# Attention and expert block: last ten steps reordered, lead-in rebuilt, first loads reissued in order of need

**Profile.** One profiled execution on the slowest core, in us unless ns is written; L12 is line 12 of the kernel. 1 busy time (PEld: TensorE's weight loads), 2 busy tenths in 40 slices (PEclk: granted clock), 3 DMA queues, 4 the chain that ended last, 5 costly groups with the idle time before them and its releaser, 6 DMA issues.

```text
span 645.0 us, 11220 instructions
## 1 busy us (share of the span) xinstructions
PE 623.3 (97%) x3704; PEld 548.6 (85%) x3704; DVE 480.6 (75%) x906; ACT 419.5 (65%) x956; POOL 477.2 (74%) x396
## 2 busy tenths in 40 slices
PE   6889999999999999999999999999999999999786
PEld 6567888898988989898898989889898988988776
DVE  6658677875887778786778758877787867887774
ACT  4656676766767666767767667676667677675640
POOL 2495869867897878868698678978778786976641
PEclk8899999999999999999999999999999999999999
DMA  8311011102011021100121020110211000000000
GB/s 268 131 67 34 34 49 67 34 1 67 17 66 34 2 77 37 69 2 34 50 66 33 1 67 17 67 33 2 74 37 71 1 2 18 1 1 1 9 26 33
DMA packets 23192, 27.31 MB, mean 42 GB/s; under 512 B 1888, under 2 KB 16736, under 8 KB 23136
## 3 DMA queue, kind: packets, MB, share of 16 engines
q1 hardware_dynamic: 23136, 26.60, 12.2%
HBM read 25.55 MB, written 1.05 MB: 41 GB/s over the span
## 4 chain that ended last, share of the span: by engine, by line
PE 82%; DVE 7%; issue 4%; ACT 4%; POOL 1%; DMA 1%; SPq 1%; POOLq 0%; DVEq 0%; ACTq 0%
PE h_ps L599 13%; PE h_ps L601 12%; PE h_ps L600 12%; PE part_ps L509 12%; PE wo_ps L572 6%; PE y_ps L627 6%; PE o_ps L559 6%; PE h_ps L627 6%; PE s_ps L524 2%; PE s_ps L523 2%; PE s_ps L522 2%; PE pt_ps L546 2%; DMA w_raw<-in_L_ffn_w 1%; PE pt_ps L533 1%; POOL w_lo L1206 1%
## 5 line engine op out<-in xcount | busy, mean ns | idle before, releaser
L1102 DVE SCALAR_TENSOR_TENSOR unit_sb<-unit_sb,h_ps 128x512 f32<-128x512 f32 x128 | 87.5, 684 | 95.2 <-ACT unit_sb L815 95.1
L1253 POOL TENSOR_TENSOR h_lo<-unit_sb,h_hi 128x512 fp32r<-128x512 f32 x64 | 87.1, 1361 | 46.1 <-ACT h_hi L822 46.1
L822 ACT CAST h_hi<-unit_sb 128x512 fp32r<-128x512 f32 x128 | 79.7, 623 | 61.1 <-DVE unit_sb L1102 59.6
L1245 POOL TENSOR_TENSOR pt_lo<-pt,pt_hi 128x512 fp32r<-128x512 f32 (+1 forms) x64 | 81.9, 1280 | 30.3 <-ACT pt_hi L794 30.3
L599 PE MATMUL h_ps<-h_hi,w_hi 128*128 128x512 f32 x256 | 101.3, 396 | 2.6 <-POOL w_lo L1206 2.6
L786 ACT ACTIVATE st<-st,low 128x128 f32<-128x128 f32 x128 | 50.4, 396 | 77.9 <-DVE low L1033 77.9
L601 PE MATMUL h_ps<-h_hi,w_lo 128*128 128x512 f32 x256 | 100.2, 391 | 0.0
L600 PE MATMUL h_ps<-h_lo,w_hi 128*128 128x512 f32 x256 | 100.2, 391 | 0.0
L815 ACT ACTIVATE unit_sb<-h_ps 128x512 f32<-128x512 f32 x128 | 76.1, 595 | 31.6 <-PE h_ps L601 30.2
L1206 POOL TENSOR_TENSOR w_lo<-w_raw,w_hi 128x512 fp32r<-128x512 f32 x64 | 95.7, 1510 | 1.3 <-ACT w_hi L705 0.8
L1221 POOL TENSOR_TENSOR rot_sin<-swapped,sin_sb 128x512 f32<-128x512 f32 x48 | 62.8, 1308 | 36.1 <-ACT swapped L752 36.1
(11 more groups left out here) (146 smaller groups left out, 1898.1 us busy)
## 6 DMA issues: line engine op xcount, KB each, us to landing
w_raw<-in_L_ffn_w SPq DMA_DIRECT2D x16, 512.0 KB, 3.3
w_raw<-in_L_ffn_w SPq DMA_DIRECT2D x8, 1024.0 KB, 5.0
wa_raw<-in_L_attn_W_pack SPq DMA_DIRECT2D x16, 128.0 KB, 2.5
wa_raw<-in_L_attn_W_pack SPq DMA_DIRECT2D x8, 256.0 KB, 2.7
wo_raw<-in_L_attn_W_o SPq DMA_DIRECT2D x8, 256.0 KB, 2.6
acc<-in_L_attn_hidden SPq DMA_DIRECT2D x4, 256.0 KB, 4.5
out<-acc SPq DMA_DIRECT2D x8, 128.0 KB, 1.7
cos_sb<-in_cos SPq DMA_DIRECT2D x1, 512.0 KB, 6.0
```

The costliest lines, as they stand in the source:

```text
L822: nc.scalar.copy(halves_of(layer)[0][:, c, :], unit_sb[:, c % 2, :]).then_inc(hhi_done, 1)
L1102: nc.vector.scalar_tensor_tensor(unit_sb[:, c % 2, :], unit_sb[:, c % 2, :], 1.0, h_ps[c % 2][:, :], ALU.add, ALU.mult).then_inc(silu_done, 1)
L1245: nc.gpsimd.tensor_tensor(pt_lo[:, cols], pt[:, cols], pt_hi[:, cols].bitcast(F32), ALU.subtract).then_inc(ptlo_done, 1)
L1253: nc.gpsimd.tensor_tensor(lo[:, c, :], unit_sb[:, c % 2, :], hi[:, c, :].bitcast(F32), ALU.subtract).then_inc(hlo_done[0], 1)
```

**Timings so far.**

| | before |
|---|---|
| median of 3 runs | 647.12 us (645.65 to 648.17) |
| profiled execution | 647.13 us, span 645.0 us |
| TensorE busy | 623.3 us, 97% of the span |
| VectorE, ScalarE, GpSimd busy | 480.6, 419.5, 477.2 us |
| chain that ended last | PE 82%, DVE 7%, issue 4%, ACT 4%, POOL 1%, DMA 1% |

**Computes.**

```python
xn = layernorm(x)                                  # x: (1, 1024, 256), eps 1e-5
qkv = xn @ W_pack                                  # 16 query heads, 8 key and 8 value heads of 128
q, k = rope(q), rope(k)
k, v = causal_conv2(k, conv_k), causal_conv2(v, conv_v)   # w0 * previous token + w1 * token
p = softmax(mask(q @ k.T / sqrt(128)))             # causal, window of 128 tokens
attn = (p @ v) @ W_o
gates = normalised top 4 of softmax(xn @ router_w) # 8 experts
h1 = silu(xn @ w1[e]); h2 = silu(h1 @ w2[e])       # 256 -> 512 -> 512, all experts on all tokens
ffn = sum_e gates[:, e] * (h2 @ w3[e])             # 512 -> 256
return x + attn + ffn
```

**Change tried.** Lead-in: SyncE issues all first loads in another order, the identity right behind half of x and the first key weights, cos and sin in two halves with semaphores of their own, w2 of expert 0 no longer behind the transposes (the normalised x now lives in `rot` and `st`, not in `w2_raw`). The variance chain has two vector operations less. `transpose_x` goes tile by tile; the second half of x is normalised, transposed and split inside step 2 of the lead-in. 15 warm-up matmuls stand before the first transposes and 7 behind them, where 22 stood before them. The first two row blocks of the first w2 are split wholly by GpSimd in step 2. Everywhere, `attend`, `project_out` and output tile 0 of a quarter take all terms of the high halves first and wait for the low ones only then. In the last ten steps pieces move to other slots and steps, and the low half of the last two probability tiles is made by VectorE. The diff, cut to its core:

```diff
-WARM_UP = 22
+WARM_UP = 15
+BRIDGE = 7
...
         TAIL = {55: [None, None, ("y", LAST, 0), ("y", LAST, 1)],
-                56: [None, None, ("y", LAST, 2), None],
+                56: [None, None, None, ("y", LAST, 2)],
                 57: [None, None, ("y", LAST, 3), None],
-                58: [None, None, ("h", 2, LAST, 1, 0), None],
+                58: [("h", 2, LAST, 1, 0), None, None, None],
                 59: [None, None, ("h", 2, LAST, 1, 1), None],
                 60: [None, None, ("h", 2, LAST, 1, 2), None],
                 61: [None, None, ("h", 2, LAST, 1, 3), None],
-                62: [None, None, ("y", LAST, 4), None],
-                63: [None, None, ("y", LAST, 5), ("y", LAST, 6)],
+                62: [None, None, ("y", LAST, 4), ("y", LAST, 5)],
+                63: [None, None, ("y", LAST, 6), None],
                 64: [None, None, ("y", LAST, 7), None]}
+        LAST_PROBS = UNITS - 2
...
-            for n in range(X_LOADS):
-                ts = slice(n * TILES // X_LOADS, (n + 1) * TILES // X_LOADS)
-                sp.dma_start(acc[:, ts, :], x_v[:, ts, :]).then_inc(x_in[n], 16)
-            load_group(0)
-            load_expert(w1_raw, w1_v, 0, w1_in)
+            load_rows(sp, 0)
+            load_rows(sp, 1)
+            sp.dma_start(wa_raw[:, :, slot_cols(K_SLOT)],
+                         pack_v[:, :, HEADS * P:(HEADS + 1) * P]).then_inc(first_key_in, 16)
             sp.dma_start(ident[:, :], ident_c).then_inc(ident_in, 16)
+            sp.dma_start(w1_raw[:, :, :], w1_v[0]).then_inc(w1_in, 16)
+            load_rows(sp, 2)
+            load_rows(sp, 3)
+            load_turns(0)
+            sp.dma_start(wa_raw[:, :, Q0_SLOT * P:V_SLOT * P], pack_v[:, :, 0:GROUP * P]).then_inc(wa_in, 16)
...
+            load_expert(w2_raw, w2_v, 0, w2_in)
+            load_turns(1)
...
             load_expert(w3_raw, w3_v, 0, w3_in)
             load_wo(0)
-            sp.wait_ge(xt_mm, HALVES * KC)
-            load_expert(w2_raw, w2_v, 0, w2_in)
...
             def transpose_x(half):
 
-                pe.wait_ge(xn_done, (half + 1) * TILES // 2)
-                for k in range(KC):
-                    for t in range(TILES // 2):
+                for t in range(TILES // 2):
+                    pe.wait_ge(xn_done, half * TILES // 2 + t + 1)
+                    for k in range(KC):
...
             def attend(g, i, u):
-                wait(pe, ptlo_done, u + 1)
+                wait(pe, pthi_done, u + 1)
...
-                terms = [(a, b, kt) for kt in ((0, 1) if i else (1,))
-                         for a, b in ((v_hi, pt_hi), (v_hi, pt_lo), (v_lo, pt_hi))]
+                tiles = (0, 1) if i else (1,)
+                terms = [(a, pt_hi, kt) for kt in tiles for a in (v_hi, v_lo)] + [(v_hi, pt_lo, kt) for kt in tiles]
                 for n, (a, b, kt) in enumerate(terms):
+                    if n == 2 * len(tiles):
+                        wait(pe, ptlo_done, u + 1)
...
             def project_out(g, i, u):
-                wait(pe, olo_done, u + 1)
+                wait(pe, ohi_done, u + 1)
...
+                    if n == 2 * GROUP:
+                        wait(pe, olo_done, u + 1)
...
             def output(e, tile):
+                if t == 0:
+                    terms = [(h2_hi, b, k) for k in range(IC) for b in (w3_hi, w3_lo)]
+                    terms += [(h2_lo, w3_hi, k) for k in range(IC)]
...
-                    if t == 0 and n % 3 == 0:
+                    if t == 0 and n < 2 * IC and n % 2 == 0:
+                        wait(pe, hhi_done, 2 * quarter_no + IC + k + 1)
+                    if t == 0 and n >= 2 * IC:
                         wait(pe, hlo_done[k % 2], quarter_no + IC // 2 + k // 2 + 1)
...
-                if lead_in(g) and i == 1:
+                if lead_in(g) and i == 2:
                     transpose_x(1)
...
+            keep_warm(WARM_UP)
             pe.wait_ge(ident_in, 16)
             transpose_x(0)
+            keep_warm(BRIDGE)
             steps(pe, step)
...
+            def low_probs(i, u):                     # on VectorE
+                wait(dve, pthi_done, u + 1)
+                nc.vector.tensor_tensor(pt_lo[:, :], pt[:, :], pt_hi[:, :].bitcast(F32),
+                                        ALU.subtract).then_inc(ptlo_done, 1)
...
+            def first_weights(k):                    # on GpSimd
+
+                pool.wait_ge(w2_in, 16)
+                nc.gpsimd.tensor_copy(w2_hi[:, k, :], w2_raw[:, k, :]).then_inc(w2first_done, 1)
+                pool.wait_ge(w2first_done, k + 1)
+                nc.gpsimd.tensor_tensor(w2_lo[:, k, :], w2_raw[:, k, :], w2_hi[:, k, :].bitcast(F32),
+                                        ALU.subtract).then_inc(w2lo_done, 1)
...
-                if unit_exists(u0):
+                if unit_exists(u0) and u0 < LAST_PROBS:
                     low_probs(g0, i0, u0)
...
+                if lead_in(g) and i == 2:
+                    first_weights(0)
```

More of the change, by code:

```diff
@@ L184, in block_kernel @@
         rstd = sb("rstd", [P, TILES])
-        newton = sb("newton", [P, TILES])
+        eps = sb("eps", [P, 1])
         spare = sb("spare", [P, 1])
@@ L361, in refills @@
                 n = g + ahead
+                if kind == "w2" and k < FIRST_W2 and lead_in(g):
+                    continue
                 first = 1 if kind in ("wa", "w1") else 0
@@ L392, in w3_chunks, with load_rows @@
             return slice(2 * k, 2 * k + 2)
+        def load_rows(eng, n):
+            ts = slice(n * TILES // X_LOADS, (n + 1) * TILES // X_LOADS)
+            eng.dma_start(acc[:, ts, :], x_v[:, ts, :]).then_inc(x_in[n], 16)
         block = ctx.enter_context(nc.Block())
@@ L464, in transpose_x @@
             def transpose_x(half):
-                pe.wait_ge(xn_done, (half + 1) * TILES // 2)
-                for k in range(KC):
-                    for t in range(TILES // 2):
+                for t in range(TILES // 2):
+                    pe.wait_ge(xn_done, half * TILES // 2 + t + 1)
+                    for k in range(KC):
                         last = nc.tensor.transpose(xt_ps[half * KC + k][:, t * P:(t + 1) * P],
                                                    xn(half * TILES // 2 + t)[:, k * P:(k + 1) * P], ident[:, :])
-                    last.then_inc(xt_mm, 1)
+                        if t == TILES // 2 - 1:
+                            last.then_inc(xt_mm, 1)
             def router():
@@ L497, in project @@
                 pe.wait_ge(walo_done, 4 * g + slot + 1)
-                pe.wait_ge(xlo_done, KC * (half + 1))
+                if p:
+                    pe.wait_ge(xlo_done, KC * (half + 1))
                 before_g, before_p = (g, p - 1) if p >= 1 else (g - 1, NPARTS - 1)
@@ L508, in project @@
                 for n, (a, b, k) in enumerate(terms):
+                    if p == 0 and n % 3 == 0:
+                        pe.wait_ge(xlo_done, k + 1)
                     last = nc.tensor.matmul(part_ps[:, :], a[:, k, slot_cols(slot)], b[:, k, toks],
@@ L566, in project_out @@
                 wait(pe, wolo_done, g + 1)
-                wait(pe, olo_done, u + 1)
+                wait(pe, ohi_done, u + 1)
                 wait(pe, acc_done, u)
-                terms = [(a, b, h) for h in range(GROUP)
-                         for a, b in ((ot_hi, wo_hi), (ot_hi, wo_lo), (ot_lo, wo_hi))]
+                terms = [(ot_hi, b, h) for h in range(GROUP) for b in (wo_hi, wo_lo)]
+                terms += [(ot_lo, wo_hi, h) for h in range(GROUP)]
                 for n, (a, b, h) in enumerate(terms):
+                    if n == 2 * GROUP:
+                        wait(pe, olo_done, u + 1)
                     last = nc.tensor.matmul(wo_ps[:, 0:HIDDEN], a[:, i % 2, h * P:(h + 1) * P], b[:, h, :],
@@ L584, in hidden @@
                     pe.wait_ge(xlo_done, KC * (half + 1))
-                    if c == 0 and half == 0:
-                        wait(pe, w1lo_done, KC * e + KC)
                     chunks, w_hi, w_lo = KC, w1_hi, w1_lo
@@ L594, in hidden @@
                         wait(pe, hlo_done[k % 2], pair_no(unit) - IC // 2 + k // 2 + 1)
+                    if layer == 1 and c == 0 and half == 0:
+                        wait(pe, w1lo_done, KC * e + k + 1)
                     if layer == 2 and c == 0 and half == 0:
@@ L675, in _, with keep_warm @@
             pe.wait_ge(zeroed, 3)
-            for _ in range(WARM_UP):
-                nc.tensor.matmul(y_ps[:, 0:P], k_hi[:, 0:P].bitcast(F32), k_lo[:, 0:P].bitcast(F32), start=True, stop=True)
+            def keep_warm(count):
+                for _ in range(count):
+                    nc.tensor.matmul(y_ps[:, 0:P], k_hi[:, 0:P].bitcast(F32), k_lo[:, 0:P].bitcast(F32),
+                                     start=True, stop=True)
+            keep_warm(WARM_UP)
             pe.wait_ge(ident_in, 16)
             transpose_x(0)
+            keep_warm(BRIDGE)
             steps(pe, step)
@@ L688, in deviations @@
```

(59 more changed lines are left out.)

47 lines of the change are left out of this document (25 added, 22 removed).

**Predicted.** TensorE, busy 97% of the span, was taken to bound the kernel, so only the two ends could be won: 647.1 - 6.2 (lead-in) - 4.0 (tail) = 636.9 us, between 632.5 and 641.5.

**Outcome.** Change in run time: -0.71%.

| | before | after |
|---|---|---|
| median | 646.99 us (644.71 to 648.17, 7 runs) | 641.54 us (640.96 to 642.44, 7 runs) |
| profiled execution | 647.13 us, span 645.0 us | 642.44 us, span 640.6 us |
| TensorE busy | 623.3 us | 622.5 us |

The ratio is 0.9929, with a 95% interval of 0.9915 to 0.9944: 4.6 us faster by the ratio, 5.4 us by the medians. 10.2 us were forecast.

A forecast was written before the change was run, and what follows sets the result against it.

The forecast's parts named there:

- The identity and the early start: Lead-in, first 11.00 us: the identity lands before the first normalised tile, so TensorE's 2.4 us wait goes; 2.4 us.
- The clock and the second half of x: Lead-in, 11 to 20 us: warm-up bridge keeps the clock up and the wait for x's second half goes; 2.0 us.
- The first w2: Lead-in: waits of 2.6 us for the first w2's low half shorten as load and GpSimd start earlier; 1.8 us.
- The tail: End of the kernel: waits before the value transposes, for pt_lo and for h_lo shorten; 4.0 of 7.1 us taken.
- the 2.1 us in front of the value transposes: Tail: TensorE's wait of 2.1 us there is now filled by a hidden piece; part of the 7.1 us.
- the case of a slower end: GpSimd stalls in step 2, loads crowd out x, clock stays halved longer: about 650 us; slower given chance 0.02.

**Why the prediction was half right.**

The forecast was 636.9 us, by 6.2 us from the lead-in and 4.0 us from the tail; measured were 641.5 us, 4.6 us (by the ratio) to 5.4 us (by the medians) faster. The direction was right. Both terms of the sum were too large: the lead-in alone, with the old tail, measured 3.3 us (2.1 to 4.5), the tail alone, with the old lead-in, 2.8 us (1.7 to 3.8).

**The main cause of the gain** is that TensorE starts its real work earlier and loses less at the end: the first projection at 10.26 instead of 13.84 us, at full clock, of which 3.1 us reach the stream; and high halves first, with VectorE for the last two low halves of the probabilities, which took the 3.5 us of waits for pt_lo and the 1.5 us for h_lo off TensorE. **The main cause of the missing half** is that each end got new waits. Of the 7.0 us won at the first hidden chunk 3.3 were gone at its tanh on ScalarE and 2.1 more at its silu on VectorE. In the tail 7.1 us of waits went and 4.5 us of new ones came, among them 2.1 us in step 56 and 1.8 us in step 58, and a stretch at 1.2 GHz behind an idle time costs up to 1.55 us more. In the profiles the lead-in adds up to 3.6 (first projection) + 3.4 (first hidden chunk beyond it) - 3.3 (tanh) - 2.1 (silu) + 1.5 (behind the first silu) = 3.1 us.

**The identity and the early start (forecast 2.4 us): right, and too small.** The identity no longer delays anything; the first projection is 3.6 us earlier.

**The clock and the second half of x (forecast 2.0 us): half of this step failed.** The granted clock from 11 to 20 us was 0.62 before and is 1.00 now, with 7 dummy matmuls between transposes and projection; the first hidden chunk starts 7.0 us earlier. But of the 2.3 us that TensorE idled there only 0.55 was a wait for the second half of x; 1.7 was one for the low half of the first. And the forecast took the wait for the second half as gone because it stood behind hidden work on TensorE. Its normalising, 4 us, was moved in VectorE's list to a place between the key's rope and the first silu, and VectorE runs there without a pause: rope at 15.65, normalising from 16.26, first silu at 20.13 us, although the tanh that feeds this silu was done at 17.94. That is the 2.1 us. TensorE's next hidden chunks need a bank that this silu frees, and in seven profiles with the second half normalised in step 2 the stream follows the first silu: the fifth comes 15.2 us behind it, wherever the first stands between 18.8 and 21.4 us. With the normalising made 0.58 us shorter the stream came 0.58 us nearer to the rope; with all of it moved in front of the rope the second projection came 4.2 us later. The place of TensorE's instruction was read; the place of its producer's was not.

**The order of the loads and ScalarE's list: not in the sum, and the other 3.3 us.** The tanh of the first chunk stands in ScalarE's list behind the first key projection, the deviations of the second half and a table load of 1.28 us. ScalarE takes the first key projection only when the taps have landed, at 14.45 us, after 2.07 us of waiting, and VectorE's rope, its normalising and the first silu follow from there. With the taps issued right behind w1 it waited 3.64 us for the query weights instead, and the kernel took 642.3 us, no less: the two 8 KB loads held up what stood behind them on the queue (54 GB/s from 6 to 8 us, against 335). But neither the copy nor the rope reads the taps; the wait for them stands ahead of the whole stream in both lists, and ScalarE first uses them at 28.78 us. Moving these waits to their first readers was not tried; by an estimate from the 2.07 us of waiting up to 2 us of the lead-in hang on it.

**The first w2 (forecast 1.8 us): about right.** From the first silu on the stream gains another 1.5 us, in every kernel with this lead-in and the normalising in step 2, and the wait for the low half fell from 2.6 to 1.0 us. No run changed this part alone; by the silus 0.9 us are lost between the second and the third, around which the second half of x is now transposed and split, and 2.5 us won between the fourth and the fifth, where w2 is needed. A cost of this part was missed: the subtraction that GpSimd now does in step 2 stands beside VectorE's normalising, and the first of its four operations loses 1.15 us there.

**The tail (forecast 4.0 of 7.1 us of waits): direction right, the new waits too small.** The forecast left 3.1 us for waits that surface elsewhere. In a profile of the changed tail without a fall of the clock the tail gives 2.6 us, and so do the waits: 8.2 us from 580 us on before, 5.6 after. The longest new one was overlooked: in step 56 an output tile moved one slot back, and the projection part that it stood in front of now waits 2.1 us for VectorE's rope, where it waited 0.2. No run put this tile back. The forecast also counted the 2.1 us in front of the value transposes as filled by the hidden piece. It was filled, and 1.8 us of idle time came behind the transposes, for ScalarE's and VectorE's split of the values, which the piece had covered before. With the piece back in its old slot the kernel took 640.7 us, ratio 0.9910, against 0.9929 with it moved; the two intervals overlap. That the move gains the 2.1 us that it fills is refuted; whether leaving it out gains 1.2 us is open, since the piece in its old slot also takes away the idle time behind which the clock fell.

**The fall of the clock: a cost the forecast put only into the case of a slower end, and only for the lead-in.** In the profiled execution the granted clock is 0.66 from 605 to 610 us, right behind the idle time, and full elsewhere in the tail while TensorE works. Steps 58 to 59 take 6.96 us there. In the profiles with the clock at 1.00 there they take 5.41 to 5.45 us, with 14 dummy instructions in the idle time and without them. So the fall costs 1.5 us where it comes. With the dummy instructions the kernel takes 640.8 us, ratio 0.9906 (0.9892 to 0.9921), against 0.9929 (0.9915 to 0.9944); that they make the fall rarer is likely by the mean clocks of the executions (at least 0.998 in four of six, in none of seven without), not shown by a profile. The Trainium skill (TensorE: Matmul & The Clock Gate, Part 1, What's actually happening) says that idle throttles the array to half of its clock and that the gate's timing does not follow the kernel's start, so that the place of a transition varies between runs; by that rule the trace agrees: the same old tail ran at 1.00 from 600 to 610 us in the kernel before and at 0.78 and 0.88 with the new lead-in.

**What stays open.** How much of the 3.1 us is the lead-in and how much the execution. With the new lead-in the first silu differs by 1.3 us between profiles (19.35 to 20.64 us); ScalarE starts on the first key projection between 13.12 and 15.00 us in them, when the taps have landed, and this accounts for three of the four. With the old lead-in the first silu stood at 21.73 us in the kernel before and at 20.07 with only the tail changed, with granted clocks of 0.53 and 0.88 from 15 to 20 us. Against the latter profile the changed kernel's stream is only 2.1 us earlier. Open too is whether the sum of the two parts alone (6.1 us) is truly above both together (4.6), which the intervals do not decide.

**What to carry to other kernels.**

When a wait of one engine is hidden behind other work, read where its producer's instructions go in the producer's own list, and what stands behind them there; a wait is gone only if both lists have room. Put the wait for a load in front of the first instruction that reads it, not in front of the stream. Before filling an idle time by moving a piece, ask what that piece covered: here one idle time came back 0.3 us shorter, 1.8 for 2.1, and the moved output tile opened one of 2.1 us. An idle time of TensorE of about 2 us can cost more than its length, since here the work behind it ran at 1.2 GHz in some profiles; a few matmuls on nothing in it are cheap to try.

**What the runs showed of the hardware.**

One stretch at 1.2 GHz costs 1.55 us at step 58 and 0.9 to 1.0 us at step 56, in the same code. Behind the same idle time of 1.8 us in step 58 the clock fell in three profiles of the changed tail and stayed at 1.00 in a fourth; the two steps took 6.96 to 6.99 us in the three and 5.41 us in the fourth. Behind the 2.1 us of step 56 it fell in four others. No profile shows both falls.

VectorE's operations stand longer beside GpSimd's work. The four 128x256 normalising operations of the first half took 1.39 us together in the kernel before, with GpSimd idle; those of the second half 2.62 us, with GpSimd in its own work from 14.85 to 17.08 us:

```profile
8.15 1.39 DVE L922 TENSOR_SCALAR w_raw<-acc,mv,rstd 128x256 f32<-128x256 f32 x4
...
14.61 2.62 DVE L922 TENSOR_SCALAR w_raw<-acc,mv,rstd 128x256 f32<-128x256 f32 x4
```

With operations of 8 columns the first one still stood for 0.96 us. The Trainium skill (SBUF — State Buffer, Who interferes with whom) says that among engines only the port pair of these two contends, that a tensor_scalar can take it, and that it is locked, not split: a loser waits for the whole instruction. By that rule the trace agrees: VectorE's first operation started at 17.79 and the second at 19.16 us, right behind the end of GpSimd's subtraction at 19.09.
